# Eleven places for the blocks of a recurrent chain, V projected behind K, and a last stage on VectorE and ScalarE

## The diff under test

- The second matrix's last five blocks no longer have fixed places. Each matrix's block order is rotated from step to step (by 6 blocks for the first, 5 for the second), so a step begins with the blocks with which the step before ended; those stay in SBUF. A plan made ahead gives each load one of 11 places: 4 of the ring, 5 that were "kept", 2 in half of x's former space once V is done. PLACES is a new list.
- The probability pieces of a group share 5 places instead of 8, so that space comes free.
- V is projected directly behind K, ahead of Q. x is laid out by own and other rows, so Q reads its rows with unit stride.
- The high half of Q and of K is loaded once and copied to its second partitions by ScalarE.
- The broadcast stays in PSUM, its bias added by a matmul. x's own rows are loaded once, for both uses; their mean is left out, as it drops out of the layer norm. The last stage has no large operation on GpSimd; the sum of squares is ScalarE's.

```diff
-W_K, W_Q, W_V, W_G, W_O = 0, 1, 1 + PAIRS, 2 + PAIRS, 2 + PAIRS + D // CW
+W_K, W_V, W_Q, W_G, W_O = 0, 1, 2, 2 + PAIRS, 2 + PAIRS + D // CW
-PIECE_AT = [REP * sum(PIECE_W[:j]) for j in range(NJ)]
+PIECE_PLACE = (0, 1, 2, 0, 1, 2, 3, 4)
+PIECE_AT = [REP * sum(PLACE_W[:n]) for n in PIECE_PLACE]
 SLOTS += [("k", 1, e, part) for e in range(2) for part in range(2)]
+SLOTS += [("v", j) for j in range(NJ)]
 SLOTS += [("q", p, e, part) for p in range(PAIRS) for e in range(2) for part in range(2)]
-SLOTS += [("v", j) for j in range(NJ)]
-PARTS, RING, KEEP = KT // 2, 4, 5
+PARTS, RING, EARLY, LATE = KT // 2, 4, 5, 2
+PLACES_N = RING + EARLY + LATE
+HELD = (6, 5)
+ORDERS = [[[divmod(_n, PARTS) for _n in range(CH * PARTS)] for _ in range(2)]]
+for _ in range(STEPS - 1):
+    ORDERS.append([_o[-_n:] + _o[:-_n] for _o, _n in zip(ORDERS[-1], HELD)])
...
+    for _m in range(2):
+        for _n, (_c, _part) in enumerate(ORDERS[_step][_m]):
+            GROUPS.append([_burst(1 + CH * _m + _c, _c if _m else None, _part, _n == 0, _n == CH * PARTS - 1)])
...
+def place_blocks():
+    holds, at_hand = set(), set()
+    for step in range(STEPS):
+        for m in range(2):
+            n = PARTS + (2 * step + m) * CH * PARTS
+            if step:
+                at_hand.update(range(n, n + HELD[m]))
+            if step < STEPS - 1:
+                holds.update(range(n + CH * PARTS - HELD[m], n + CH * PARTS))
+    loads = [b for b in range(NB) if b not in at_hand]
...
+LATE_AFTER, LAST_LOADS = 20, 15
+PLACE_OF, PLAN = place_blocks()
...
 PLACES = [
-    0, 1, 4, 4, 4, 4, 5, 6, 6, 8, ... 416, 422, 425, 430, 430, 441,
+    1, 4, 4, 5, 5, 5, 8, 8, 8, 8, ... 418, 421, 425, 428, 428, 428,
...
 def load_q(g):
-                for p0, part in ((0, 0), (HD, 0), (2 * HD, 1)):
+                for p0, part in ((0, 0), (2 * HD, 1)):
...
-                    if name == "burst" and n in RING_NO and RING_NO[n] + RING < len(RING_BURSTS):
+                    if name == "burst" and n in LOAD_AFTER:
                         sp.wait_ge(ring_used, n + 1)
-                        load_burst(RING_BURSTS[RING_NO[n] + RING])
+                        for b in LOAD_AFTER[n]:
+                            load_burst(b)
...
-                    if g and u == FIRST_UNIT[j]:
-                        act.wait_ge(pv_done, NJ * (g - 1) + j + 1)
-                        act.wait_ge(add_done, (NJ - 1) * (g - 1) + max(j, 1))
+                    if u == FIRST_UNIT[j]:
+                        before = [i for i in range(NJ) if PIECE_PLACE[i] == PIECE_PLACE[j] and i < j]
+                        held, of = (before[0], g) if before else (max(i for i in range(NJ) if PIECE_PLACE[i] == PIECE_PLACE[j]), g - 1)
+                        if of >= 0:
+                            act.wait_ge(pv_done, NJ * of + held + 1)
+                            act.wait_ge(add_done, (NJ - 1) * of + max(held, 1))
...
+                if s in HIGH_COPY_AT:
+                    g = HIGH_COPY_AT[s]
+                    act.wait_ge(q_in[g % 3], 32 * (g // 3 + 1))
+                    nc.scalar.activation(qs[g % 3][HD:2 * HD], f32(qs[g % 3][0:HD]), ACT.Copy).then_inc(qh_done, 1)
+                    act.wait_ge(k_in[g % 3], 16 * (g // 3 + 1))
+                    nc.scalar.activation(ks[g % 3][2 * HD:QR], f32(ks[g % 3][0:HD]), ACT.Copy).then_inc(kh_done, 1)
...
+                if s in MEAN_AT:
+                    nc.scalar.activation(junk[:].rearrange("p a b -> p (a b)"), gate[:, i, :], ACT.Square, bias=zmean[:, i:i + 1],
+                                         accum_out=zsq[:, i:i + 1]).then_inc(zsq_done, 1)
...
+            def mean_of(i):
+                A = gate[:, i, :]
+                link(nc.vector.tensor_tensor(A, A, spread[:], ALU.mult))
+                link(nc.vector.scalar_tensor_tensor(A, xs[i], rsx[:, SHARE * i:SHARE * i + 1], A, ALU.mult, ALU.add,
+                                                    accum_out=zsum[:, i:i + 1]))
+                nc.vector.tensor_scalar(zmean[:, i:i + 1], zsum[:, i:i + 1], -1.0 / D, None, ALU.mult).then_inc(zmean_done, 1)
+                link(nc.vector.scalar_tensor_tensor(centred[i % 2], A, zmean[:, i:i + 1], outg, ALU.add, ALU.mult))
+            def rstd_of(i):
+                nc.vector.scalar_tensor_tensor(gate[:, i, :], centred[i % 2], zrstd[:, i:i + 1], outb, ALU.mult, ALU.add
+                                               ).then_inc(z_done, 1)
+            def sum_of_tile(i):
+                link(nc.vector.tensor_tensor(A, A, s_sb[i], ALU.mult))
+                nc.vector.tensor_tensor(A, A, xs[i], ALU.add).then_inc(a_done, 1)
```

More of the change, by code:

```diff
@@ L49 @@
 PIECE_W = [OWN - SUB * j for j in range(NJ)]
-PIECE_AT = [REP * sum(PIECE_W[:j]) for j in range(NJ)]
-PROBS = REP * sum(PIECE_W)
+PIECE_PLACE = (0, 1, 2, 0, 1, 2, 3, 4)
+PLACE_W = [PIECE_W[PIECE_PLACE.index(n)] for n in range(5)]
+PIECE_AT = [REP * sum(PLACE_W[:n]) for n in PIECE_PLACE]
+PROBS = REP * sum(PLACE_W)
 MX = []
@@ L77 @@
 SLOTS += [("o", 0, i) for i in range(NQ)] + [("o7",)] + [("o", c, i) for c in range(1, D // CW) for i in range(NQ)]
-CHAIN_SLOTS = SLOTS.index(("o", 2, 2))
-SLOTS += [("end", i) for i in range(2 * NQ)]
-PREP, STORE = {1: W_K, SLOTS.index(("x", NJ - 2)): W_K + 1}, {}
+CHAIN_SLOTS = len(SLOTS)
+SLOTS += [("end", i) for i in range(3 * NQ)]
+PREP, STORE = {1: W_K, SLOTS.index(("x", NJ - 2)): W_V, SLOTS.index(("v", 0)): W_Q}, {}
 for _s, _slot in enumerate(SLOTS):
@@ L137, with give @@
 UNITS = 2 + 2 * CH
[L139 to L145, removed]
+def place_blocks():
[8 more added lines that the diff above has]
+    loads = [b for b in range(NB) if b not in at_hand]
+    free = [(-1, p) for p in range(RING)] + [(-1, RING + 2 + n) for n in range(EARLY - 2)] + [(-1, RING), (-1, RING + 1)]
+    late = [(LATE_AFTER, RING + EARLY + n) for n in range(LATE)]
+    place_of, loaded, plan = {}, {}, []
+    pending = list(loads)
+    def give(limit):
+        while pending and free:
+            only_ring = len(pending) <= LAST_LOADS
+            mine = next((f for f in free if not only_ring or f[1] < RING), None)
+            if mine is None:
+                return
+            free.remove(mine)
+            b = pending.pop(0)
+            assert mine[0] < b, (mine, b)
+            place_of[BURSTS[b][0]] = mine[1]
+            plan.append((b, mine[1], mine[0]))
+    for b in range(NB):
+        give(b)
+        loaded[b] = place_of[BURSTS[b][0]]
+        if b not in holds:
+            free.append((b, loaded[b]))
+        if late and b == LATE_AFTER:
+            free.extend(late)
+            late = []
+    assert not pending
+    return loaded, plan
+LATE_AFTER, LAST_LOADS = 20, 15
+PLACE_OF, PLAN = place_blocks()
+LOAD_AFTER = {}
+for _b, _p, _f in PLAN:
+    LOAD_AFTER.setdefault(_f, []).append(_b)
+LOAD_NO = {}
+for _b, _p, _f in PLAN:
+    LOAD_NO[_b] = sum(1 for _x, _y, _ in PLAN if _y == _p and _x <= _b)
+IN_NO = {_b: max(LOAD_NO[_x] for _x, _p, _ in PLAN if _p == PLACE_OF[_b] and _x <= _b) for _b in range(NB)}
+LAST_USE = {_p: max(_b for _b in range(NB) if PLACE_OF[_b] == _p) for _p in range(PLACES_N)}
+FIRST_LOADS = LOAD_AFTER.pop(-1)
 SUM_OF = {}
@@ L191 @@
 CHAIN = place_chain()
[L194 to L209, removed]
+_at = {a: s for s, c in enumerate(CHAIN) for a in c[0] + c[1]}
+BC_AT = _at[("bc", 1)]
+PREP[max(_at[("burst", max(LAST_USE[RING + EARLY + n] for n in range(LATE)))] + 1, SLOTS.index(("s", KV - 1, 6)))] = W_O
+assert len(PREP) == NCHUNK
+MEAN_AT = {BC_AT + 1 + i: i for i in range(NQ)}
+RSTD_AT = {s + 2: i for s, i in MEAN_AT.items()}
+SUM_AT = {max(s + 3, SLOTS.index(("o", D // CW - 1, i)) + 1): i for s, i in MEAN_AT.items()}
+assert len(SUM_AT) == NQ
+MX_AT, TURN_AT, HIGH_COPY_AT = {}, {}, {}
+_s = SLOTS.index(("g", 1, 2))
 for _g in range(KV):
     if _g:
-        _s = max(_s + 1, A_SLOTS + 2, A_SLOTS + (_g - 2) * NST + 11)
+        _s = max(_s + 1, A_SLOTS + 3, A_SLOTS + (_g - 2) * NST + 11)
+    HIGH_COPY_AT[_s - 1] = _g
     for _k in range(NMX):
-        _at = _s + (11 * _k // 20 if _g == 0 else 3 * _k // 5 if _g == 1 else 5 * _k // 6)
+        _at = _s + (8 * _k // 20 if _g == 0 else 3 * _k // 5 if _g == 1 else 5 * _k // 6)
         MX_AT.setdefault(_at, []).append((_g, _k))
@@ L298, in build_kernel @@
         mask_f = at("mask_f", R_AT, [P, 2 * P + SUB])
[L299 to L304, removed]
+        v_sb = at("v_sb", V_AT, [P, NJ, KV * HD])
+        ACC_AT = X_AT + PROBS
+        QS2_AT = LATE_AT + LATE * 2 * D
+        KS1_AT = QS2_AT + REP * OWN
+        RINV_AT = KS1_AT + T
+        assert ACC_AT + REP * OWN <= LATE_AT and RINV_AT + 2 * OWN <= X_AT + 2 * KT * T
+        KS2_AT = HL_AT + (KV - 2) * OWN
         pr = at("pr", X_AT, [P, PROBS])
@@ L368, in build_kernel @@
         tp_full, tp_free = sem("tp_full"), sem("tp_free")
[L369 to L370 removed]
+        place_in = [sem(f"place_in{i}") for i in range(PLACES_N)]
         ring_used, fsb_done = sem("ring_used"), sem("fsb_done")
@@ L374, in build_kernel @@
```

(55 more changed lines are left out.)

331 lines of the change are left out of this document (143 added, 188 removed), and 14 rows, old and new, of the table PLACES.

## The computation

```python
xn = layernorm(x)                                  # x: 4 x 1024 x 1024
q, k, v = heads(xn @ wq.T), heads(xn @ wk.T), heads(xn @ wv.T)   # 32, 8 and 8 heads of 32
q, k = rope(q), rope(k)
s = causal_softmax(q @ k.T / sqrt(32)) @ v @ wo.T
t = layer_norm(xn, in_gamma, in_beta)[:, -1] @ agg_w + agg_b     # the last token alone: one row
for _ in range(4):                                 # the chain: two matrices of 16 MB, used in every step
    h = gelu(layer_norm(t, pn_gamma, pn_beta) @ d1_w + d1_b)     # 1024 -> 4096
    t = t + h @ d2_w + d2_b                                      # 4096 -> 1024
b = t @ bc_w + bc_b
g = silu(layer_norm(xn + sigmoid(xn @ gate_w + gate_b) * b, out_gamma, out_beta))
out = x + s * g
```

## Where the time went without the edit

| what | before |
|---|---|
| time, median of 3 runs | 634.11 us (631.58 to 636.15) |
| profiled execution, its own time | 629.57 us |
| its span (slowest core, core 5) | 627.6 us |
| spans of the 8 cores | 607.9 to 627.6 us |
| busy: TensorE, VectorE, GpSimd, ScalarE | 521.2, 301.9, 222.2, 186.2 us |
| moved by DMA | 171.91 MB, mean 274 GB/s |
| granted TensorE clock, mean of core 5 | 0.921 |

### Profiler output for the unedited kernel

The page is one execution under the profiler, slowest core; times in us unless marked ns, Lnnn a source line. Parts: engine busy times, 40 slices in busy tenths (PEclk is TensorE's granted clock), DMA queues, the critical chain, the costliest instruction groups (busy, mean ns, idle before and its releaser), DMA issues.

```text
span 627.6 us, 8945 instructions; the slowest of 8 cores (607.9 to 627.6 us)
## 1 busy us (share of the span) xinstructions
PE 521.2 (83%) x3501; PEld 296.4 (47%) x3501; DVE 301.9 (48%) x594; ACT 186.2 (30%) x305; POOL 222.2 (35%) x150
## 2 busy tenths in 40 slices
PE   3577997999699699869899999978898997999920
PEld 2444754566477476553243434323242432478920
DVE  5624233344103154215467556725666714465997
ACT  4423021111321001013233436413343663552210
POOL 3500131011100000012525756551657495921454
PEclk9799899799899899988979899998897997999975
DMA  8998999999989999988979999996995798845003
GB/s 245 304 340 290 348 254 306 321 317 303 313 264 327 276 320 326 319 247 291 328 240 317 333 306 329 336 320 160 328 284 226 296 308 298 335 168 202 1 0 134
DMA packets 30025, 171.91 MB, mean 274 GB/s; under 512 B 4128, under 2 KB 5024, under 8 KB 11808
## 3 DMA queue, kind: packets, MB, share of 16 engines
q1 hardware_dynamic: 29728, 171.28, 84.1%
q10 hardware_dynamic: 256, 0.07, 0.0%
HBM read 162.87 MB, written 8.39 MB: 273 GB/s over the span
## 4 chain that ended last, share of the span: by engine, by line
PE 39%; DMA 30%; DVE 11%; POOL 7%; issue 6%; SPq 3%; ACT 3%; DVEq 0%; ACTq 0%; POOLq 0%
DMA ring<-in_chain_w 19%; PE cp L1134 11%; PE pb L1034 11%; DMA q_scratch<-r 7%; PE pa L1048 5%; PE pb L1092 4%; POOL acc L579 4%; PE pb L1059 3%; DMA qs<-q_scratch 2%; SPq L491 2%; DVE hl L846 1%; DVE mxa L883 1%; POOL rstd L590 1%; DMA kept<-in_x 1%; DVE junk L876 1%
## 5 line engine op out<-in xcount | busy, mean ns | idle before, releaser
L770 ACT ACTIVATE pr<-pb 128x512 f32<-128x512 f32 (+1 forms) x160 | 84.7, 555 | 119.1 <-PE pb L1092 71.3
L579 POOL TENSOR_TENSOR acc<-acc,pr 128x1536 f32<-128x1536 f32 (+5 forms) x48 | 102.8, 2142 | 28.8 <-ACT pr L770 25.1
L876 DVE CUSTOM_DVE_ANT_0 junk<-pa,mask_q 128x256 bf16<-128x256 f32 (+1 forms) x128 | 66.1, 553 | 60.8 <-PE pa L1048 55.5
L1134 PE MATMUL cp<-ring,t_pad 128*4 128x512 f32 (+1 forms) x576 | 77.8, 634 | 18.7 <-DMA ring<-in_chain_w 18.7
L1034 PE MATMUL pb<-xt,hl 128*128 128x512 f32 x288 | 77.2, 427 | 6.1 <-POOL hl L648 6.1
L1034 PEld LDWEIGHTS pb<-hl,xt 128*128 128x128 f32 x576 | 73.2, 197 | 16.7 <-issue 13.8
L1034 PE MATMUL pb<-hl,xt 128*128 128x256 f32 x576 | 77.3, 292 | 0.0
L1048 PE MATMUL pa<-ks,qs 96*128 96x512 f32 (+1 forms) x192 | 70.3, 425 | 5.4 <-DVE mxa L876 2.3
L1034 PEld LDWEIGHTS pb<-xt,hl 128*128 128x128 f32 x288 | 58.3, 207 | 29.8 <-issue 11.1
L1092 PE MATMUL pb<-qs,ks 97*128 97x512 f32 (+1 forms) x160 | 65.6, 431 | 5.3 <-DMA qs<-mt 5.3
L874 DVE TENSOR_REDUCE mxa<-pa 128x1 f32<-128x512 f32 x64 | 42.1, 686 | 32.6 <-PE pa L1048 32.0
(11 more groups left out here) (118 smaller groups left out, 479.4 us busy)
## 6 DMA issues: line engine op xcount, KB each, us to landing
ring<-in_chain_w SPq DMA_DIRECT2D x116, 1024.0 KB, 10.8
raw<-in_main_w SPq DMA_DIRECT2D x10, 1024.0 KB, 11.6
qs<-q_scratch SPq DMA_DIRECT2D x24, 256.0 KB, 7.2
kept<-in_chain_w SPq DMA_DIRECT2D x5, 1024.0 KB, 25.9
kept<-in_x SPq DMA_DIRECT2D x8, 512.0 KB, 6.8
q_scratch<-r SPq DMA_DIRECT2D x8, 512.0 KB, 9.5
raw_o<-in_main_w SPq DMA_DIRECT2D x4, 1024.0 KB, 8.4
k_scratch<-r SPq DMA_DIRECT2D x4, 512.0 KB, 10.7
```

Source lines behind the costliest of these rows:

```text
L579: nc.gpsimd.tensor_tensor(acc[:, :, SUB * j:OWN], acc[:, :, SUB * j:OWN], piece(j), ALU.add).then_inc(add_done, 1)
L770: nc.scalar.activation(piece(j)[:, :, c0:c0 + w], st[n % len(st)][:, 0:REP * w] .rearrange("p (h t) -> p h t", h=REP), ACT.Exp, scale=SCAL ...
L876: last = nc.vector.tensor_tensor_reduce(out=junk[:, k % 2, n * w:(n + 1) * w], in0=at_, in1=mask_q[:, 512 - w:512], scale=1.0, scalar=3 * ...
L1134: last = nc.tensor.matmul(cp[r:r + rows, :], lhs(kh * PARTS + part), place[:, kh, nb * 512:(nb + 1) * 512], start=start, stop=stop)
```

## On the chip

Slower: a run takes 2.7% more time than it did.

| | before | changed |
|---|---|---|
| time, median | 633.79 us (631.58 to 636.15, 4 runs) | 649.77 us (648.99 to 650.76, 4 runs) |
| ratio, 95% interval | | 1.0274 (1.0238 to 1.0309) |
| profiled execution, its own time | 629.57 us | 649.83 us |
| its span (slowest core) | 627.6 us (core 5) | 648.0 us (core 1) |
| busy: TensorE, VectorE, GpSimd, ScalarE | 521.2, 301.9, 222.2, 186.2 us | 543.4, 279.4, 195.1, 215.1 us |

The change is 2.7% slower. A ratio here is that of undisturbed executions alone, as now and then one die runs some per cent longer whatever the kernel; so it is not always the quotient of the two medians.

A forecast was written before the change was run, and what follows sets the result against it. It took TensorE's instruction stream and one DMA queue, busy for 84.1% of the span, as the bounds. 634 - 15 (block waits) - 20 (tail) + 5 (added work) = 604 us; likeliest 603, 8 in 10 between 588 and 620.

The forecast's parts named there:

- The tail: Last stage: with the broadcast moved earlier, 7 us instead of 27 remain behind TensorE's last product, so 20 us are saved.
- The gain from fewer transfers: Chain-block loads: 18 of 121 saved, some 70 us of transfer, worth 15 of TensorE's 29.9 us of waits.
- I charge 5 us: Added cost: probability pieces waiting for GpSimd's additions, ScalarE's copies, and Q and K loads queued behind more blocks; 5 us.
- GpSimd's additions holding up the reuse of probability places: Attention groups: a piece replacing an earlier one waits for GpSimd's additions, the first taking 4.0 us; within the 5 us charged.
- ScalarE's copies of high halves: Attention groups: ScalarE copies the high halves of Q and K, about 3 us per group; within the 5 us charged.
- the tail saves only half: Last stage, in the slower case: the shorter tail saves 10 us instead of 20.
- The strongest way to be slower that it named: Eight groups stall 4 us each on ScalarE's waits for Q loads and GpSimd; tail saves half; slower by over 1%: 0.06.
- 641 us: Whole kernel's time in the strongest slower case: 634 + 32 - 10 - 15.

## Looking back

### Why the prediction was wrong

It forecast 603 us (588 to 620) and a gain; measured were 649.8 us for 633.8, ratio 1.027.

The tail was right. The prediction said that with the mean, variance and SiLU of the tiles beside the output products 7 us would be left behind TensorE's last product for 27. Measured: 6.0 for 27.1, medians of the cores.

The gain from fewer transfers, "It is worth at most the waits it can end: I take 15 of the 29.9 us", was mis-sized. The change keeps more of the chain's blocks in SBUF from one step to the next; the loads went from 121 to 103 blocks of 1 MB, and the slowest core's waits for blocks from 30.8 to 22.8 us (mean of the cores 21.9 to 15.4). With the 18 loads given back and nothing else changed the kernel took 0.65% more, 4 us, with intervals that overlap. The waits for blocks that remain stand mostly at the ends of the second matrix (155 to 182, 288 to 295 and 414 to 420 us on the slowest core); that the held blocks leave few free places there is argued from the plan of loads, not shown by a run.

The step that failed outright is the sum of what the change adds, "I charge 5 us": everything ahead of the tail became 43 us longer (16.6 up to the gate, 7.4 up to the first exponential, 5.9 in the groups, 13.4 in the output products; medians of the cores), with the saved waits for blocks already in it. It looked for the cost in GpSimd's additions holding up the reuse of probability places, and in ScalarE's copies of high halves. The copies took the 3 us a group that it gave them, and cost nothing that can be measured (ratio 1.033 without them, 1.027 with them). It did not ask what the new list of places does (the points in TensorE's order at which the chain's 136 blocks stand), put that at nothing, and took the blocks as the same work wherever they stand. TensorE's instructions were indeed the same (3,501 and 3,505), but it was busy for 26.6 us longer and idle for 16.9 us longer ahead of the tail (medians of the cores). With 0.97 us taken for each block that moved, an estimate, 21 of the 43 us are the groups'.

The main cause is that new interleaving. It sets TensorE's order so that more small VectorE operations which TensorE needs at once (the last maximum of a group, the norm at a step's boundary) fall into GpSimd's long additions. An operation of 8 columns, 0.17 us by itself, took 2.3 to 4.0 us there, until the addition ended; TensorE's waits for such results rose from 6.5 to 17.8 us (mean of the cores). Behind such waits its granted clock was 0.50 (1.2 of 2.4 GHz) for 3 to 20 us each: the clock time lost (time times one less the granted clock) between the gate and the tail rose from 15.6 to 35.7 us. What shows it:
- The new list in the otherwise old kernel brings the waits (13.9 us for the maxima, 11.1 for the chain's small results), the old list in the otherwise new kernel has them no more (6.7 and 0.0). Both of these kernels waited some 50 us for blocks and took 13% and 12% more than the kernel before, so they show whose the waits are and not what they cost.
- GpSimd's additions cut into four, with nothing else changed, give the changed kernel 2.1% (ratio 1.0063 for 1.0274) and the kernel before nothing (0.999). In the changed kernel the groups took 252.5 us with them for 263.9. With them cut in both kernels, the change costs 0.7%.
- Useless products in TensorE's waits, so that no wait is shorter but the clock stays up, give the changed kernel 2.2% (1.0053). The kernel before was not run with them, so what they would give there is not known.

The Trainium skill, SBUF — State Buffer, section "SBUF: two separate sides", calls the port pair that VectorE and GpSimd share an exclusive lock, "not a bandwidth split"; this case's trace agrees (3.62 us for 8 columns, ending with GpSimd's 3.96 us, which began first). The Trainium skill, TensorE: Matmul & The Clock Gate, section "What's actually happening", has an idle TensorE fall to 1.2 GHz; the granted clock of 0.50 behind a wait of 4.54 us agrees. By that section of the Trainium skill activity brings full clock back; here the clock stayed at 0.50 for 16 us in which TensorE was busy for 15.61, and there the measurement decides.

A second part: the output products take 13.4 us longer (71.0 for 57.6), which gives back over half of the tail's gain. The prediction's sum had them at no cost; its bad case, "the tail saves only half", named the size and no mechanism. 7.0 us of it is a wait for the low half of the last head group's output, which stood on GpSimd behind a tile's variance, and that behind ScalarE's squares and VectorE's means. With the means begun four slots later that wait was gone, the output products took 62.4 us and the ratio was 1.021, within the noise of 1.027.

The strongest way to be slower that it named (Q loads stuck behind up to eleven blocks, 4 us in each of the eight groups) did not happen: on the slowest core there was one wait of 9.2 us, at the first group alone. That its 641 us lies near the measured 650 is mostly luck.

With means later, additions cut and the other waits filled, the changed kernel took 0.985 of the kernel before, whose own waits were left as they are. So the forecast gain was there in part, and was given back.

What stays open: the gate ends 16.6 us later (285.7 for 269.1) with 11.5 blocks more ahead of it, which at 0.97 us a block (at full clock) explains 11 us; the rest, and 3 us between the gate and the first exponential beyond its four blocks, is not traced to one cause. A kernel with V behind Q again was not tried, nor one with probability places that are not shared.

### What to carry to other kernels

A fixed order in which one engine does two jobs is tuned against everything that the other engines do at that moment: move it, and price it anew, above all where a small operation of one engine sits between a long one of GpSimd and a wait of TensorE. Read TensorE's busy time for equal instructions beside its idle time: if it grows, look for the waits ahead of the half-clock stretches, and cut them short or keep TensorE at work. A resource that is 84% busy on average is worth only the waits that end on it; here 18 loads of 1 MB less were worth some 4 us.

### What the runs showed of the hardware

- VectorE operations of 8 columns, `TENSOR_TENSOR` and `TENSOR_SCALAR` alike, were held until a GpSimd addition ended (3.62 us for 3.96; 2.85 and 2.25 us under 5.37 us of two additions). Against four additions of 448 columns, 4.43 us together, an operation of 8 columns took 0.80 us.
- In the profiled execution of the changed kernel the four cores of die 1 had a granted clock of 0.81 in the projections, while die 0 stood at 0.96 (both 60 to 180 us, core 6 and then core 1):

```profile
60.00:180.00 120.00, 120.00 (x655) 79.19 (x653) 30.66 (x33) 22.66 (x31) 12.21 (x7) 0.81 0.98 296
```

```profile
60.00:180.00 120.00, 109.53 (x659) 70.57 (x657) 29.53 (x32) 22.77 (x31) 12.22 (x7) 0.96 1.01 304
```

  TensorE did as much in both (655 and 659 instructions), and the gate ended at 279 to 289 us on die 1 and at 282 to 287 us on die 0 (medians 3 us apart): in a stretch with DMA at 0.95 to 1.01 on the eight cores the lower clock took mostly idle time away. The slowest core, core 1, is of die 0 and had no 0.81 at all, so the loss of the change does not rest on it. The Trainium skill, TensorE: Matmul & The Clock Gate, section "Seeing it yourself", has such a level, 13/16 of full speed for a whole die; the trace agrees with 0.81 on four cores of one die. It does not agree on when: die 0 did the same work without it, and in four other traces of this case such a stretch of 120 to 153 us stood on two cores of a die alone. There the measurement decides.
- Useless bf16 products of 512 columns kept the granted clock up: with them in TensorE's waits the clock time lost in the last four groups was 0.0 us (medians of the cores), for 12.5 us without them.
